# A graph network on one core: column sums taken ahead of the products, a skip connection added by VectorE, and another order of TensorE's work in the SAGE layers

## The edit

In layers 0 and 1 the column sum of h comes from the column sums of its factors: sum(x) @ Wr + sum(mean) @ Wl. ACT's lift of the dense half-unit accumulates sum(x) as it writes (`accum_out`), DVE adds the means (`count_y`), and the small products are made in the batch norm. Layer 2 does so for the dense part only and keeps the sum of the edge results. POOL's `total_d` is gone, and DVE's adds of the dense rows, of the edge rows and of the subtracted rows in layer 0 are gone. PE's list of a beat is in another order. In the skip pass DVE adds x, PE only turns back, and ACT's norm waits for the factors only. In the fused stage one DVE add stands earlier.

```diff
@@ PE, one beat of a SAGE layer
                         if 0 <= b - 1 < NB:
                             turn_own(b - 1)
-                            turn(b - 1)
                         if live(2 * n):
                             turn_d(2 * n)
+                        if live(2 * n - 1):
+                            product_d(2 * n - 1)
+                        if 0 <= b - 1 < NB:
+                            turn(b - 1)
+                        if live(2 * n + 1):
+                            turn_d(2 * n + 1)
                         if 0 <= b - 2 < NB:
                             product(b - 2)
-                        if live(2 * n - 1):
-                            product_d(2 * n - 1)
-                        if live(2 * n + 1):
-                            turn_d(2 * n + 1)
                         if live(2 * n):
                             product_d(2 * n)
@@ POOL
-                    def total_d(q):
-                        m = parts(q // 2)
-                        pool.wait_ge(d_row.h, d_row.at(q + 1))
-                        if q >= 1:
-                            pool.wait_ge(d_summed.h, d_summed.at(q))
-                        pool.tensor_tensor(acc_p[0:m], acc_p[0:m], outd[0:m, q % DR, :, 0:D], ALU.add).then_inc(d_summed.h, 1)
@@ ACT, lift_d
-                        lift_bn(s_ht[:, q % 2, :], T_D[:, :], first).then_inc(d_lifted.h, 1)
+                        if first:
+                            ins = act.activation(o, i, ACT.Identity, accum_out=x_sum[:, q:q + 1])
+                        else:
+                            ins = act.activation(o, i, ACT.Relu, bias=bn_col[:, 1:2], scale=bn_col[:, 0:1],
+                                                 accum_out=x_sum[:, q:q + 1])
+                        ins.then_inc(d_lifted.h, 1)
@@ ACT, mean
+                            if l < 2:
+                                act.wait_ge(n_ysum.h, n_ysum.at(b - 1))
...
-                                                 scale=inv_cnt[:, c:c + 1])
+                                                 scale=inv_last[:, c:c + 1])
@@ DVE, count and count_d
-                        gather_sum(acc_s[:, 0:n], "as", eo[:, b % OR, 0:n, 0:D], ALU.add)
+                        if l == 2:
+                            gather_sum(acc_s[:, 0:n], "as", eo[:, b % OR, 0:n, 0:D], ALU.add)
                         gather_sum(acc_q[:, 0:n], "aq", s_sqe[:, b % 2, 0:n], ALU.add)
                         if first:
-                            gather_sum(acc_s[:, 0:n], "as", s_zg[:, b % 3, 0:n], ALU.subtract)
...
+                    def count_y(b):
+                        n = width(b)
+                        dve.wait_ge(n_mean.h, n_mean.at(b + 1))
+                        if b:
+                            dve.wait_ge(n_ysum.h, n_ysum.at(b))
+                        dve.tensor_tensor(acc_s[:, 0:n], acc_s[:, 0:n], s_y[:, b % 2, 0:n], ALU.add).then_inc(n_ysum.h, 1)
...
-                        if first:
-                            gather_sum(acc_s[0:m], "as", outd[0:m, q % DR, :, 0:D], ALU.add)
...
+                        if l < 2 and 0 <= b - 1 < NB:
+                            count_y(b - 1)
                         if 0 <= b - 4 < NB:
                             count(b - 4)
@@ skip pass, PE back
-                        pe.matmul(o, ident[:, :], xin[:, u % ZR, q % 2 * GT:q % 2 * GT + GT, :].rearrange("p j d -> p (j d)"),
-                                  start=True, stop=False)
                         for j in range(GT):
-                            mm = pe.matmul(o[:, j * D:(j + 1) * D], ht[:, q % 2, j * D:(j + 1) * D], ident[:, :],
-                                           start=False, stop=j == GT - 1)
+                            mm = pe.transpose(o[:, j * D:(j + 1) * D], ht[:, q % 2, j * D:(j + 1) * D], ident[:, :])
@@ skip pass, ACT norm
-                        act.wait_ge(k_dve.h, k_dve.at(q + 1))
+                        act.wait_ge(k_fac.h, k_fac.at(u + 1))
@@ skip pass, DVE, ahead of stats(q)
+                    def add_x(q):
+                        u = q // 2
+                        dve.wait_ge(k_sum.h, k_sum.at(q + 1))
+                        if q >= 4:
+                            dve.wait_ge(k_act.h, k_act.at(q - 3))
+                            dve.wait_ge(k_dve.h, k_dve.at(q - 3))
+                        x4 = xin[:, u % ZR, q % 2 * GT:q % 2 * GT + GT, :]
+                        dve.tensor_tensor(ub[:, q % 4], total[q % 4].rearrange("p (j d) -> p j d", j=GT), x4, ALU.add)\
+                           .then_inc(k_add.h, 1)
@@ fused stage, DVE
+                        if has(n - 11):
+                            residual(n - 11, OUT)
                         if has(n - 10):
                             leak(n - 10, 3)
                         if has(n - 4):
                             aggregate(n, n - 4, ATT)
                         if has(n - 11):
                             lift_rows(n - 11, 3)
-                            residual(n - 11, OUT)
                             stats(n - 11, OUT)
```

More of the change, by code:

```diff
@@ L228, in gnn @@
         acc_q = sg("acc_q", [P, GT, D])
-        acc_p = sg("acc_p", [P, GT, D])
+        x_sum = sg("x_sum", [P, NGD])
+        inv_last = sg("inv_last", [P, COLP])
         s_rows = sg("s_rows", [P, RING * (D + 1)])
@@ L257, in gnn @@
         d_put = [sem(f"d_put{k}") for k in range(DR)]
-        d_turned, d_lifted, d_mult, d_row, d_squared, d_summed, d_sq_in, d_masked = (
-            sem(n) for n in ("d_turned", "d_lifted", "d_mult", "d_row", "d_squared", "d_summed", "d_sq_in", "d_masked"))
-        n_used, n_state, n_mean, n_turned, n_lifted, n_own_t, n_own_l, n_mult, n_row, n_row_g, n_squared, n_counted, n_slot, n_zero = (
+        d_turned, d_lifted, d_mult, d_row, d_squared, d_sq_in, d_masked = (
+            sem(n) for n in ("d_turned", "d_lifted", "d_mult", "d_row", "d_squared", "d_sq_in", "d_masked"))
+        n_used, n_state, n_mean, n_turned, n_lifted, n_own_t, n_own_l, n_mult, n_row, n_row_g, n_squared, n_counted, n_slot, n_ysum = (
             sem(n) for n in ("n_used", "n_state", "n_mean", "n_turned", "n_lifted", "n_own_t", "n_own_l", "n_mult", "n_row",
-                             "n_row_g", "n_squared", "n_counted", "n_slot", "n_zero"))
+                             "n_row_g", "n_squared", "n_counted", "n_slot", "n_ysum"))
         n_put = [sem(f"n_put{k}") for k in range(OR)]
@@ L366, in index_masks @@
                                      fx[:, 7:8])
+            dve.tensor_tensor(inv_last[:, 0:COLS], inv_cnt[:, :], lastm[:, :], ALU.mult)
             dve.tensor_copy(lrow[:, 0:1], sl_all[:, COLS - 1:COLS])
@@ L386, in chain_counts @@
             go(dve.reciprocal(inv_cnt_fix[:, :], inv_cnt_fix[:, :]))
+            go(dve.tensor_tensor(inv_last[:, COLS:COLP], inv_cnt_fix[:, :], has_fix[:, :], ALU.mult))
         def sage_layer(l):
@@ L448, in _ @@
                         pool.wait_ge(ld_idx.h, ld_idx.at(IDX))
[L449 to L457, removed]
+                    for b in range(NB):
                         if first and b == CB:
@@ L644, in _ @@
                 def _(act):
[L645 to L648, removed]
                     def lift_d(q):
@@ L653, in lift_d @@
                             act.wait_ge(d_mult.h, d_mult.at(q - 1))
-                        lift_bn(s_ht[:, q % 2, :], T_D[:, :], first).then_inc(d_lifted.h, 1)
+                        m = parts(q // 2)
+                        o = s_ht[:, q % 2, :].rearrange("p (j n) -> p j n", j=GT)[:, :, 0:m]
+                        i = T_D[:, :].rearrange("p (j n) -> p j n", j=GT)[:, :, 0:m]
+                        if first:
[4 more added lines that the diff above has]
+                        ins.then_inc(d_lifted.h, 1)
                     def square_d(q):
@@ L689, in lift_own @@
                             act.wait_ge(n_mult.h, n_mult.at(b - 1))
-                        lift_bn(s_ot[:, b % 2, 0:n * D], T_O[:, 0:n * D], first).then_inc(n_own_l.h, 1)
+                        if first:
+                            ins = act.copy(s_ot[:, b % 2, 0:n * D], T_O[:, 0:n * D])
+                        else:
+                            ins = act.activation(s_ot[:, b % 2, 0:n * D], T_O[:, 0:n * D], ACT.Relu, bias=bn_col[:, 1:2],
+                                                 scale=bn_col[:, 0:1])
+                        ins.then_inc(n_own_l.h, 1)
                     def square(b):
@@ L839, in take_d @@
                             dve.wait_ge(d_put[q % DR].h, d_put[q % DR].at(16 * (q // DR)))
-                            dve.wait_ge(d_summed.h, d_summed.at(q - DR + 1))
+                            dve.wait_ge(d_squared.h, d_squared.at(q - DR + 1))
                         o, z = outd[:, q % DR, :, 0:D], O_D[:, :].rearrange("p (j d) -> p j d", j=GT)
@@ L859, in _ @@
                     dve.memset(acc_s[:, :, :], 0.0)
-                    dve.memset(acc_q[:, :, :], 0.0)
-                    go(dve.memset(acc_p[:, :, :], 0.0))
-                    dve.sem_inc(n_zero.h, 1)
```

(100 more changed lines are left out.)

10 lines of the change are left out of this document (3 added, 7 removed).

## What the kernel has to compute

```python
def _sage_bn_relu(x, src, dst, Wl, Wr, b, gamma, beta):
    N = x.shape[0]
    agg = jax.ops.segment_sum(x[src], dst, num_segments=N)
    deg = jax.ops.segment_sum(jnp.ones_like(dst, dtype=x.dtype), dst, num_segments=N)
    mean_nbr = agg / jnp.maximum(deg, 1.0)[:, None]
    h = mean_nbr @ Wl + x @ Wr + b
    mu = jnp.mean(h, axis=0)
    var = jnp.var(h, axis=0)
    h = gamma * (h - mu) * jax.lax.rsqrt(var + EPS) + beta
    return jax.nn.relu(h)
...
x = _layernorm(x + _L0_gnn_ref(x, edge_index, ...), axis=-1)       # 3 SAGE layers
x = _layernorm(x + _L1_gnn_ref(x, src, dst, ...), axis=-1)         # mean block
x = _layernorm(x + _L2_gnn_ref(x, src, dst, ...), axis=-1)         # attention block
x = _layernorm(x + _L3_gnn_ref(x, edge_index, edge_attr_16, ...), axis=-1)   # 5 GAT layers
```

## Baseline

| what | value |
|---|---|
| time, median of 3 | 13352.21 us |
| profiled execution: time, span | 13364.99 us, 13362.6 us |
| busy over the span | PE 65%, PE weight load 50%, DVE 68%, ACT 49%, POOL 53% |
| layer 0 of SAGE | about 0 to 1130 us of the span |
| layer 1 | about 1800 to 2920 us |
| layer 2 | about 2930 to 4050 us |
| skip pass | about 4060 to 5050 us |
| fused stage of mean, attention and first GAT products | about 5240 to 7900 us |

### Its profile

How to read it: one execution, slowest core, us unless ns; L and a number is a source line. 1 busy time by engine, 2 the same in 40 slices (tenths; PEclk the granted TensorE clock), 3 DMA queues, 4 the chain that set the end, 5 groups by cost and what they waited for, 6 DMA issues and landing times. The chain is left out here.

```text
span 13362.6 us, 184949 instructions
## 1 busy us (share of the span) xinstructions
PE 8693.3 (65%) x49289; PEld 6642.5 (50%) x49289; DVE 9108.5 (68%) x29960; ACT 6493.5 (49%) x15432; POOL 7112.5 (53%) x6481
## 2 busy tenths in 40 slices
PE   5663046666667778999999978556644656565830
PEld 5663036656665556777777755334422334333410
DVE  7885248878886557777777756466666878687930
ACT  4442025544555666666666656444444544353333
POOL 7775776646660003233322245477476757575757
PEclk9987567877888999999999999888877888797755
DMA  5653245545446873444444444333255656465632
GB/s 177 190 184 107 86 138 162 164 136 164 161 161 192 263 256 136 153 154 156 155 154 153 148 134 146 102 98 104 83 178 162 182 148 184 142 184 146 184 106 81
DMA packets 1073916, 2042.83 MB, mean 153 GB/s; under 512 B 179271, under 2 KB 338343, under 8 KB 1069183
## 3 DMA queue, kind: packets, MB, share of 16 engines
q1 hardware_dynamic: 891148, 1679.54, 38.0%
q0 software_dynamic: 175680, 347.00, 10.3%
q10 hardware_dynamic: 6066, 4.48, 0.1%
HBM read 1063.76 MB, written 982.31 MB: 153 GB/s over the span
## 5 line engine op out<-in xcount | busy, mean ns | idle before, releaser
L2555 POOL DMA_INDIRECT grows<-gat_tab,new_i x1568 | 1705.3, 1088 | 828.9 <-issue 505.8
L1567 POOL TENSOR_TENSOR res<-y,norm_rows 128x512 f32<-128x512 f32 x196 | 248.5, 1268 | 1605.1 <-ACT y L1759 1605.1
L2060 POOL DMA_INDIRECT grows<-tab_y,new_i x784 | 754.6, 963 | 525.5 <-issue 219.8
L2655 PE MATMUL pair<-turn_w,h_b 128*128 128x130 f32 x3144 | 507.5, 311 | 656.7 <-DVE h_b L2834 581.9
L1801 DVE SCALAR_TENSOR_TENSOR hl<-wt 128x512 f32<-128x512 f32 x588 | 524.8, 893 | 585.1 <-ACT wt L1735 585.1
L1759 ACT ACTIVATE y<-uo,mvs 128x128 f32<-128x128 f32 x1568 | 646.9, 485 | 551.6 <-DVE mvs L1869 551.5
L444 POOL TENSOR_TENSOR acc_p<-acc_p,s_out 128x512 f32<-128x512 f32 x392 | 593.1, 1513 | 522.8 <-DVE s_out L847 516.8
L1567 POOL TENSOR_TENSOR res<-yin,norm_rows 128x512 f32<-128x512 f32 x196 | 332.6, 1697 | 999.9 <-DMA yin<-tab_y 997.0
L565 PE MATMUL bank<-sage_r,s_ht 128*128 128x128 f32 x4704 | 688.0, 293 | 249.6 <-DVE s_out L847 123.4
L575 PE MATMUL bank<-ident,s_y 128*128 128x128 f32 x1179 | 271.7, 372 | 887.9 <-ACT s_y L669 886.5
L2655 PEld LDWEIGHTS pair<-turn_w,h_b 128*128 128x128 f32 x3144 | 436.3, 214 | 732.8 <-DVE h_b L2834 636.2
(11 more groups left out here) (501 smaller groups left out, 30477.4 us busy)
## 6 DMA issues: line engine op xcount, KB each, us to landing
gat_tab<-rows_o SPq DMA_DIRECT2D x776, 260.0 KB, 2.6
gat_tab<-eo SPq DMA_DIRECT2D x392, 260.0 KB, 2.7
spare<-gat_tab SPq DMA_DIRECT2D x392, 260.0 KB, 3.6
sage_tab<-s_out SPq DMA_DIRECT2D x388, 256.0 KB
spare<-own_x SPq DMA_DIRECT2D x294, 256.0 KB
zin<-sage_tab SPq DMA_DIRECT2D x146, 512.0 KB, 4.4
tab_y<-sk_yo SPq DMA_DIRECT2D x146, 512.0 KB, 6.9
tab_y<-y SPq DMA_DIRECT2D x194, 260.0 KB, 2.3
```

Source lines behind the costliest of these rows:

```text
L1567: pool.tensor_tensor(res[k][:, q % RES[k]], a, bc(b, GT), ALU.add).then_inc(d_res[k].h, 1)
L2060: pool.indirect_dma_start(out=arow[:, c % ring, :], out_offset=None, in_=src_tab[:, :], in_offset=bass.IndirectOffsetOnAxis(ap=new_i[:, c: ...
L2555: pool.indirect_dma_start(out=grows[:, c % ring, :], out_offset=None, in_=tab[:, :], in_offset=bass.IndirectOffsetOnAxis(ap=new_i[:, c:c + ...
L2655: mm = pe.matmul(pair[0][:, at:at + W], h_b[:, b % 4, j * D:(j + 1) * D], turn_w[:, L, :], start=True, stop=True)
```

## A guess before measuring

It took PE and DVE waiting for each other to bound layers 1 and 2, GpSimd layer 0, PE the fused stage, no full engine the skip pass. Sum: 13352 - 175 - 20 - 55 + 10 = 13112 us, range 12980 to 13250.

## On the chip

Change in run time: -4.8%.

The kernel after takes 12709.24 us (median of 4 runs, 12696.71 to 12709.58) against 13351.77 us for the kernel before on the same chip. The ratio is 0.9518, 95% interval 0.9502 to 0.9535: 643 us less, outside the forecast range of 12980 to 13250 us.

What follows compares the result with a forecast made beforehand.

Steps and rivals of the forecast that it cites:

- What bounds layers 1 and 2: SAGE layers 1 and 2: no engine full; PE waits 3.2 us a beat for the mean, DVE 1.6 for the dense product.
- The new limit: Layers 1 and 2: edge product starts later, DVE's take still precedes the next chain steps, so that chain becomes the limit.
- The size of that term: Layers 1 and 2: of 2.4 us a beat, 0.9 kept over 98 beats and two layers, 175 us.
- The discount of 1.5 us a beat: Layers 1 and 2: not all 2.4 us a beat kept, only 0.9, because the edge product starts later.
- the forecast's way to a slower kernel: Late edge product stalls DVE 0.5 us a beat over 196 beats, skip pass loses 40 us: about 13490 us; slower 0.04.
- The two parts: Layers 1 and 2, per beat: DVE's 1.6 us dense-product wait goes; faster DVE adds without GpSimd's sums give 0.8 us more.
- The fused stage: Stage behind the skip pass: PE busy 2439.74 of 2660 us; moving one DVE add changes about nothing.
- Layer 0: First SAGE layer: GpSimd's 777 gathers in 1100 us set its pace; 20 us allowed for less contention.
- The skip pass: No engine full, transfers hold 0.85 of the DMA engines; lost PE product and ScalarE wait give 6% of 960 us, 55 us.
- The longer statistics exchange: Exchange of batch norm statistics: becomes longer and costs 10 us.

## Afterwards

### Why the prediction was wrong

The main cause of the measured 643 us is in SAGE layers 1 and 2: GpSimd no longer adds the dense rows under VectorE's work, and TensorE's new order could then use the freed time. The two layers took 2241 us before. With GpSimd's adds alone left out they took 2010 us (the kernel 13127, against 13360 on that chip), with the new order alone 2174, with the whole change 1816. So the adds are worth 231 us alone, the order 67 us alone, and both together 425, which is 127 us more than the two parts. Another 130 us come from one VectorE add moved in the fused stage, and 81 from the skip pass.

- **What bounds layers 1 and 2: right.** The forecast said that no engine is full and that TensorE and VectorE wait for each other once a beat, 3.2 and 1.6 us. With the order put back alone in the new kernel, both waits came back (2.7 and 1.6 us a beat). The new limit that it named, the loop through the late edge product, is the one in the trace.
- **The size of that term: wrong, and the step that failed.** The forecast found 2.4 us a beat to win (1.6 us of wait, 0.8 us of VectorE's adds slowed by GpSimd) and then kept 0.9 of them, because the edge product now starts late. It forecast 175 us for 196 beats; 425 us came, 2.2 us a beat. This term makes 250 of the 403 us by which the forecast lay too high. Three things were off. The slowed work was 1.3 us, not 0.8: the chain steps were slowed as well, 464 ns on average against 343 without GpSimd's adds, four a beat. The discount of 1.5 us a beat had no row behind it: in the new kernel VectorE waits 0.55 us a beat for the late edge product, about the 0.5 us that the forecast's way to a slower kernel had named, and all its idle time of a beat is 1.1 us against 2.0 before. And the late product is itself shorter, a pair of records taking 0.39 us instead of 0.64, as TensorE's granted clock rose from 0.80 to 1.00 of full speed, that is to 2.4 GHz throughout; what this is worth by itself no run separates.
- **The two parts were added as if independent.** In layers 1 and 2 they are not. With the new order alone VectorE was busy 9.8 us of an 11.0 us beat, because its adds and chain steps were still slowed (1108 and 520 ns), so the removed wait was refilled. Without the slowing it works 8.1 us of a 9.2 us beat.
- **The fused stage: wrong, the second step that failed.** The forecast saw TensorE busy for 92% of the stage and put the move of one VectorE add at about nothing; the stage gave 130 us. That add reads the PSUM bank of TensorE's next product, which waited 0.85 us a slot for it. With the add put back alone the stage took 2734 us instead of 2605 and the kernel 12833 us. On an engine that bounds a stage, 8% of idle time is the most that a move of other engines' work can win there, and the question is what ends it.
- **Layer 0: the size came near by luck.** It was forecast to give 20 us, since GpSimd's gathers set its pace, and gave 4. In the kernel before they do set it: gathers of 1110 ns on average follow one another until 1120 us, and the dense rows end at 1115 us. They became shorter with the change, which takes three VectorE adds a beat out of this layer: with TensorE's old order in the new kernel they took 1035 ns and the layer 1018 us. In the kernel after GpSimd no longer sets the pace: its gathers take 1002 ns and the last starts 62 us before the last dense square. There VectorE waits 2.5 us a beat for the late edge products (133.3 us in 54 beats), and the layer takes 1058 us. So the new order costs 40 us here, and the shorter gathers give about as much. The order alone in the kernel before left the layer as it was (1062.0 us). This layer has 24 records of the edge product a beat instead of 16; in the beat of its timeline at 500 us a pair of them took 0.63 us, the low clock.
- **The skip pass: near.** 55 us forecast, 81 measured. With ScalarE's wait for VectorE's share put back alone the pass took 841 us instead of 802, so that wait is worth 39 of them.
- **The longer statistics exchange: no cost shows** where 10 us were forecast. The stretch from layer 0 to layer 1 became 6 us shorter, and the one from layer 1 to layer 2 took 93.6 us against 94.9.

On the slowed adds the Trainium skill, page "SBUF — State Buffer", section "Who interferes with whom", states that a VectorE instruction with two SBUF inputs and a GpSimd instruction that reads SBUF exclude each other, that the order of issue decides which of them waits, and that a VectorE instruction with at most one SBUF input, outside its two-port modes, does not contend. The trace agrees in the main: a chain step of 0.34 us that began beside a GpSimd add took 0.77 us and ended 0.15 us behind it, and the 44 takes of the edge product between 2000 and 2500 us, which have one input in PSUM and ran beside such adds, took 684 ns as they do without them.

In layer 1 of the kernel before TensorE went between its two levels (1.2 and 2.4 GHz) beat after beat: in 29 of 44 beats the turn of four blocks right behind the wait of 3.2 us for the mean took 1.1 us (0.7 us in the others), and in all 44 a turn later in the beat took 0.60 us; the granted clock was 0.80. With two shorter waits of 1.8 and 1.6 us every turn took about 0.6 us and the granted clock was 1.00. The Trainium skill, page "TensorE: Matmul & The Clock Gate", section "HAM oscillation — how this bites in real kernels", describes a loop in which the engine is throttled again in every round while it waits for transfers. The trace agrees, with waits for other engines in place of transfers.

### What to carry to other kernels

Before work is handed to an idle GpSimd, compare VectorE's mean duration of one shape under that work and beside it: the difference, times its count, is what the work costs wherever VectorE is on the path (here 1.3 us a beat). Read an in-order engine's wait together with who fills the freed time; two parts of a change that each free one side of a loop can be worth more together than their sum (127 us more in layers 1 and 2), and in a stage with another limit the same part can cost (40 us in layer 0). In a stage that one engine bounds, look up what ends that engine's last gap: one consumer's read of a PSUM bank, moved ahead by a few instructions, was worth 1% of this kernel.

### What the runs showed of the hardware

- The granted clock of TensorE in layer 1 (2000 to 2500 us) was 0.80 before, 0.83 with GpSimd's adds left out, 0.89 with the new order alone and 1.00 with the whole change. The engine's longest regular wait in a beat was 3.2, 2.7, 2.5 and 1.8 us in these four.
- In the skip pass the granted clock fell from 1.00 to 0.64 when TensorE lost its 512-wide product, and yet the pass became 81 us shorter. A turn of four blocks took 1.06 us in most rounds instead of 0.60. VectorE waited 30.3 us of 500 for the second turn, against 177.7 us before.
- In layer 1 of the kernel before, one chain step a beat of VectorE ran beside a GpSimd add of 128 x 512 with both inputs in SBUF and took 837 ns instead of 340. In layer 0 of that kernel the gathers that GpSimd issued partly beside VectorE's adds took 1.35 us instead of 0.95.
- An `accum_out` on ScalarE's lift costs a second instruction of 0.19 us: its mean lift of 128 x 512 stayed at 0.77 us and a read of the accumulator followed (392 times in layers 1 and 2).
